# Two gathered expert rows: one VectorE add and four transposes in place of eight products with the identity

## The diff under test

VectorE gets a part "pair" ahead of "sum": it waits for the load, adds the second row of each token to the first, in place, and marks it. TensorE waits for that mark in place of the load's, and transposes four blocks. The list of parts gets one entry more per chunk.

```diff
-COMBINE = (["sum"], [], ["acc"])
+COMBINE = (["sum"], [], ["pair", "acc"])
...
-        front = [("combine", f - 1, c, k) for k in ("sum", "acc")]
+        front = [("combine", f - 1, c, k) for k in ("pair", "sum", "acc")]
...
                 if part == "sum":
-                    pe.wait_ge(s_back[c % 2], 16 * (n // 2 + 1))
+                    after(d, n, "pair")
...
                     for t in range(TILES):
-                        at = slice(t * P, (t + 1) * P)
-                        mm(PS[:, A_BANK, at], back[:, c % 2, t, 0:P], small("ident"), start=True, stop=False)
-                        last = mm(PS[:, A_BANK, at], back[:, c % 2, t, P:2 * P], small("ident"), start=False, stop=True)
+                        last = nc.tensor.transpose(PS[:, A_BANK, t * P:(t + 1) * P], back[:, c % 2, t, 0:P], small("ident"))
                     last.then_inc(p.mark("sum"), 1)
...
+                if part == "pair":
+                    dve.wait_ge(s_back[c % 2], 16 * (n // 2 + 1))
+                    v.tensor_tensor(back[:, c % 2, :, 0:P], back[:, c % 2, :, 0:P], back[:, c % 2, :, P:2 * P], ALU.add)\
+                        .then_inc(d.mark("pair"), 1)
```

## The computation

```python
x = x + 0.5 * _L1_ffn_ref(_layernorm(x), ...)   # router, 12 experts, top 2, a shared expert
x = x + _L1_attn_ref(_layernorm(x), ...)
x = x + 0.5 * _L1_ffn_ref(_layernorm(x), ...)
x = x + 0.5 * _L2_ffn_ref(_layernorm(x), ...)   # 8 experts, top 2
x = x + _L2_attn_ref(_layernorm(x), ...)
x = x + 0.5 * _L2_ffn_ref(_layernorm(x), ...)
# in each: out[token] = y of its first expert + y of its second expert + shared(token)
```

## Where the time went without the edit

| | us |
|---|---|
| time, median of 3 | 3265.86 (3264.47 to 3270.37) |
| profiled execution: its own time | 3266.66 |
| its span | 3264.7 |
| TensorE busy | 2676.7 (82%) |
| VectorE busy | 1816.5 (56%) |
| ScalarE busy | 1502.7 (46%) |
| L851 and L852, products with the identity, busy | 60.6 and 57.7 |
| L1859, the add into X, busy | 22.0 |

### Profiler output for the unedited kernel

One profiled execution on the slowest core, in us unless ns is written; L12 is line 12 of the kernel. 1 busy time (PEld: TensorE's weight loads), 2 busy tenths in 40 slices (PEclk: granted clock), 3 DMA queues, 4 the chain that ended last, 5 costly groups with the idle time before them and its releaser, 6 DMA issues.

```text
span 3264.7 us, 38942 instructions
## 1 busy us (share of the span) xinstructions
PE 2676.7 (82%) x9202; PEld 1399.9 (43%) x9202; DVE 1816.5 (56%) x4056; ACT 1502.7 (46%) x2486; POOL 544.0 (17%) x553
## 2 busy tenths in 40 slices
PE   6998777789998798788876997699785997966669
PEld 2443222234443576344434764367553774312223
DVE  5765888866745332677763333433244333578846
ACT  3444555434456343566643443344343442355543
POOL 0000000000015332001223332433134330000000
PEclk9998888889999898889987998799898999967779
DMA  9200000000001111000011112111111111000000
GB/s 403 92 0 0 1 0 0 0 10 0 0 13 35 46 50 49 13 18 15 14 73 42 50 43 90 34 51 54 48 38 38 52 52 55 0 0 0 0 3 22
DMA packets 82774, 122.63 MB, mean 38 GB/s; under 512 B 16061, under 2 KB 69849, under 8 KB 80436
## 3 DMA queue, kind: packets, MB, share of 16 engines
q1 hardware_dynamic: 65076, 86.54, 8.2%
q0 software_dynamic: 17536, 34.13, 3.1%
HBM read 58.46 MB, written 64.50 MB: 38 GB/s over the span
## 4 chain that ended last, share of the span: by engine, by line
PE 53%; DVE 10%; ACT 8%; issue 5%; POOL 2%; DMA 2%; SPq 0%; DVEq 0%; ACTq 0%; POOLq 0%
PE PS L1064 12%; PE PS L1083 6%; PE PS L1072 3%; PE PS L738 3%; PE PS L880 3%; ACT L1210 2%; PE PS L746 2%; POOL hs_scratch L1575 2%; PE PS L754 2%; PE PS L1001 2%; PE PS L893 2%; PE PS L1050 2%; DVE MT L1772 2%; PE PS L900 2%; PE PS L988 1%
## 5 line engine op out<-in xcount | busy, mean ns | idle before, releaser
L1575 POOL DMA_INDIRECT hs_scratch<-rows,posi x256 | 256.5, 1002 | 1634.1 <-DVE tcol L1977 987.0
L2136 DVE TENSOR_TENSOR hm<-ge,PS 128x384 f32<-128x384 f32 (+1 forms) x292 | 157.2, 538 | 402.0 <-ACT ge L1444 390.6
L1210 ACT ACT_TABLE_LOAD x276 | 354.1, 1283 | 55.6 <-DVE WB L1781 27.4
L1582 POOL DMA_INDIRECT y_scratch<-yv,yi x292 | 283.7, 972 | 527.2 <-DVE yi L2147 518.1
L1260 ACT ACTIVATE actb<-PS,SM 128x512 f32<-128x512 f32 x144 | 98.9, 687 | 278.8 <-PE PS L738 222.7
L1064 PE MATMUL PS<-WA,hT 128*128 x600 | 224.0, 497 | 1.4 <-ACT hT L1438 1.4
L1064 PE MATMUL PS<-WB,hT 128*128 x568 | 208.8, 491 | 1.9 <-ACT hT L1438 0.8
L1449 ACT ACTIVATE hmT<-PS 128x384 f32<-128x384 f32 x292 | 143.1, 490 | 139.4 <-PE PS L1072 139.4
L1444 ACT ACTIVATE ge<-PS 128x384 f32<-128x384 f32 (+1 forms) x292 | 139.3, 477 | 130.0 <-PE PS L1064 129.8
L2145 DVE TENSOR_SCALAR yv<-PS,got 128x128 f32<-128x128 f32 x292 | 102.4, 351 | 145.7 <-PE PS L1088 83.7
L1438 ACT ACTIVATE hT<-PS 128x128 f32<-128x128 f32 x292 | 80.9, 277 | 222.9 <-PE PS L1050 222.9
(11 more groups left out here) (362 smaller groups left out, 5178.4 us busy)
## 6 DMA issues: line engine op xcount, KB each, us to landing
hs_scratch<-WA SPq DMA_DIRECT2D x12, 2112.0 KB, 41.5
got<-hs_scratch SPq DMA_DIRECT2D x292, 66.0 KB, 1.8
back<-y_scratch SPq DMA_DIRECT2D x32, 512.0 KB, 4.0
WA<-in_w SPq DMA_DIRECT2D x1, 7296.0 KB, 20.1
WB<-in_w SPq DMA_DIRECT2D x1, 4736.0 KB, 15.4
y_scratch<-yv,yi POOLq DMA_INDIRECT x292, 2.2
hs_scratch<-rows,posi POOLq DMA_INDIRECT x256, 2.3
bias<-bias_scratch SPq DMA_DIRECT2D x150, 0.8 KB
```

The costliest lines, as they stand in the source:

```text
L1210: act.preload_act_table_set(name)
L1575: pool.indirect_dma_start(hs_d[:, :], bass.IndirectOffsetOnAxis(ap=posi[:, c % 2, t, k:k + 1], axis=0), rows[:, c % 2, k, t, :], None).the ...
L1582: pool.indirect_dma_start(y_d[:, :], bass.IndirectOffsetOnAxis(ap=yi[:, g % SENT:g % SENT + 1], axis=0), yv[:, g % SENT, :], None, bounds_ ...
L2136: v.tensor_tensor(hm[:, odd, 0:fw], ge[:, odd, 0:fw], PS[:, 2 + odd, 0:fw], ALU.mult)\
```

## Expected

TensorE was taken to bound the kernel at the change for most of the time, not everywhere. Round gains of 8, 14, 4 and 2 us summed to 28; less a little for VectorE, 3240 us, range 3222 to 3256 us.

## On the chip

The edit saved 0.52% of the run time.

The changed kernel takes 3247.42 us (median of 5, 3241.2 to 3252.99), the kernel before beside it 3264.47 us: ratio 0.9948, 95% interval 0.9927 to 0.9968, so about 17 us or 0.5% less. The span of the profiled execution is 3251.2 us, against 3264.7 us.

The account below looks back on a forecast made before the run.

Parts of the forecast that it names:

- First round, forecast -8 us: Round with the convolution mixer: sum moves behind the shared products ScalarE's sines await; about 1 us per chunk, 8 us gained.
- near its limit: VectorE in the first round, carrying one more add per chunk: a little taken off the 28 us gain for this.
- Second round, forecast -14 us: Route-only round: sum moves into TensorE's 3.21 us wait for H; all 1.78 us per chunk leave the chain, 14 us.
- Third round, forecast -4 us: Round with attention: 1.33 us of TensorE work go, but the add into X is no longer covered; 0.5 x 8 = 4 us.
- Fourth round, forecast -2 us: Combining alone, chunks wait for the load: add plus transposes about 0.5 us shorter than the sum, some lost again; 2 us.
- a falling clock: Fourth round: if TensorE's clock falls, some of the about 0.5 us gain is lost again; no separate size given.
- The way to the other side: First and third round: VectorE, waiting for the load and adding, delays mixer work 1.5 us per chunk, 24 us; 3274 us.

Follow-up runs that it names:

- the new work in the old places: Against the changed kernel: add and four transposes kept, but no list entry for the add, which VectorE does at the sum's place; 3258.08 us, ratio 0.9973.
- the old products in the new places: Against the kernel before: eight identity products kept, no VectorE add, but the additional list entry puts parts where the changed kernel has them; 3263.77 us, ratio 0.9985.

## Afterwards

### Why the prediction was right in the whole and wrong in its parts

**The whole.** Forecast were 3240 us and a gain of about 26; measured were 3247.42 us and 17. The sum of the forecast's four rounds was 28 us, and in the traces the four rounds give 21.6. That agreement is partly luck: the parts missed in both directions.

**The main cause of the gain.** It comes from the second and third rounds of combining, 22.8 us by the traces, while the first and fourth together lost 1.2. There 16 TensorE records per chunk (eight float32 products with the identity) became four transposes on or beside TensorE's path, and the added entry in the list of parts moved the sum of the two expert rows, in the second round, into a gap in which TensorE waits anyway. From the last expert tile to the next routing table the second round fell from 161.5 to 149.9 us (to 153.4 in a second trace with the same work in it), the third from 204.8 to 193.6. Two kernels that each make half of the change separate this: the new work in the old places gained 7.8 and 8.3 us in these rounds and 0.27% in the whole (ratio 0.9973); the old products in the new places gained 8.0 us in the second, lost 1.4 in the third, and gained 0.15% in the whole (0.9985). Neither half alone gives the 0.52% of both, though the 95% interval of the first, 0.17 to 0.36%, touches that of the whole change, 0.32 to 0.73%.

**First round, forecast -8 us, measured +0.3: the step that failed.** The prediction said that about 1 us of the time of the sum comes off each chunk, since ScalarE starts its sines on a product of the shared expert that stood behind the sum. At the handover looked at the sines did move out of the chain of waits, but the handover did not get shorter: VectorE's in-order list (tables for the sines, the new add, the add into X, then a scan) took their place, and the add into X is reached as late over the three products that now stand ahead of the sum. With the VectorE add left out the round took 452.4 us, the time of before; with the old products in the new places 456.3; with the new work in the old places 455.6. Two paths end within 1 us of each other there, and relief of one gives nothing. A part of the clock in this is open: between first and eighth add TensorE spent 70.1 us at 1.2 GHz before the change, 76.0 after it and 90.4 without VectorE's add. The forecast also took a little off because VectorE was "near its limit" in this round; in the trace of before VectorE was busy 214.0 of the 310.2 us between first and eighth add, and TensorE 254.0. What counted was VectorE's order at the handover, not its load.

**Second round, forecast -14 us, measured -11.6 (-8.0 in the second trace).** The mechanism was right: the sum left TensorE's chain of waits for the gap in which TensorE waits for the normalized input H. But the forecast took the whole 1.78 us per chunk as gained, as if nothing else could hold the chunk, and between the first and the eighth add only 6.3 us came. Part of the rest is the clock: 27.3 of 97.9 us were still at 1.2 GHz, and with twelve useless transposes per chunk in that gap 13.6 us were, and the stretch fell to 93.9 us, 10.3 less than before. The other candidate, ScalarE's wait for the scatter of the routed rows, was there before the change and grew from 15.1 to 21.6 us, and GpSimd's scatters came onto the chain of waits. It is not the cause by itself: a third buffer removed it and the stretch took 99.8 us, with 41.8 of them at 1.2 GHz, and with the useless transposes the stretch got shorter though 19.4 us of the wait stayed. What it would give at an unchanged clock was not measured.

**Third round, forecast -4 us, measured -11.2.** Between first and eighth add it was 3.5 us (5.8 and 5.1 in two later traces with the same work there), near the forecast: the add into X is indeed no longer covered. In the kernel before, TensorE had other products between the end of the sum (L852) and the product L859 that needs X; chain of waits in one chunk:

```profile
2383.48 0.22 PE PS L852 x2
...
2386.28 0.42 PE PS L931 x2
2386.70 1.05 PE PS L859 x2
```

The chain of the changed kernel, where that product is L857:

```profile
2374.42 0.42 PE PS L929 x2
2374.84 0.60 PE PS L850 x4
...
2375.46 0.70 DVE X L1861
...
2376.21 1.13 PE PS L857 x2
```

What the forecast left out is the two ends of the round: 2.3 us in the first chunk, and 5.4 us between the eighth add and the next table (3.7 in the two later traces). The kernel with the new work in the old places has only 0.7 us of the latter and the one with the old products in the new places 4.8, so it comes from the places; through which part was not traced.

**Left out: the first chunk of every round.** After some 8 us of idling for the load TensorE runs at 1.2 GHz, so the eight products cost 3.4 us there and not 1.78, and the add with four transposes took 2.0 us in place of 3.9 from the landed load to the add into X. The four rounds gained 2.1, 1.6, 2.3 and 2.2 us on the way to the first add, together 8.2 us. This comes from the removed work: with the new work in the old places these stretches are 1.5 to 2.1 us shorter than before, with the old products in the new places within 0.5 us of it. The forecast had this nowhere as a term of its own.

**Fourth round, forecast -2 us, measured +0.9.** The forecast named a falling clock as something that would take part of the gain; it took all of it and more. With four transposes per chunk TensorE was granted half its clock through the whole round (0.50 against 1.00 before) and kept it into layer 3, whose first four products then took 3.75 us in place of 1.96. The stretch from the eighth add to the end grew by 4.0 us. Without VectorE's add the round ran at half the clock as well, and the first four products took the same 3.75 us, but the next two were at the full clock again (1.12 us in place of 2.08), and the stretch took 528.7 us. With twelve useless transposes more per chunk in that round alone it fell to 526.8 us from 532.4, and the whole kernel took 3240.1 us. The Trainium skill, "TensorE: Matmul & The Clock Gate", Part 1, says that TensorE's clock passes only half its pulses after it has been idle and all of them once it is busy; the traces agree with that in both directions (0.50 behind the long waits between four transposes, 0.92 and then 1.00 with the useless ones between).

**The way to the other side**, VectorE holding up the mixer by 1.5 us per chunk, did not come: between first and eighth add the first round grew by 1.7 us in all, 0.2 us per chunk, and the third got shorter.

### What to carry to other kernels

Work taken off TensorE where it already waits for others can cost more than it gives, as in the fourth round here (+0.9 us in place of -2): look at the granted clock of that stretch and of the one behind it, and price the next products at the lower clock. Where parts are interleaved by their place in a list, an added entry moves all others; take its effect apart from that of the work with one kernel for each half. A wait that grows after a change is a candidate, not a cause: remove it alone before blaming it, and look at what has taken its place and at the clock when the time stays.

### What the runs showed of the hardware that was not expected

TensorE's clock rises on transposes alone. In the fourth round with 16 float32 transposes per chunk and no other TensorE work the granted share was 0.92 over 19.84 us, and 1.00 right behind it; with four per chunk it was 0.50 in both stretches. The Trainium skill, "TensorE: Matmul & The Clock Gate", Part 4: PE-mode transpose, says that the full clock does not engage for transposes; here the measurement differs, and it decides.

Less of a surprise, as the forecast already priced it so: a float32 transpose of 128 columns takes half of a float32 product with the identity: in the kernel before, the eight products of a chunk span 1.78 us at the full clock, 0.22 us each, and twelve transposes in a row, the filler of the fourth round, keep a distance of about 0.11 us at the full clock, from the second of these rows of TensorE's timeline (1.47 us from first start to last end, one of them 0.27 us long: 1.20 / 11):

```profile
2713.82 0.27 PE L850 MATMUL PS<-SM,back 128*128 128x128 f32 x1
2713.93 1.47 PE L854 MATMUL PS<-SM 128*128 128x128 f32 x12
```
